# Sixteen matmuls on constants per image in the first attention block of a fused vision-text network

### Which function is being tuned?

```python
def reference(x, txt, ...):                       # 32 images
    h = tok(x, ...)                               # 5 shifted copies, patches of 16x16, layernorm, matmul to 192
    h = concatenate([h, txt], axis=1)             # (32, 81, 192)
    h = h + attn(layernorm(h), w_qkv, w_proj, b_proj)        # block 0
    return h + ffn(layernorm(h), ...)             # block 1 and the experts

def attn(x, w_qkv, w_proj, b_proj):
    q, k, v = split(x @ w_qkv.T)                  # 12 heads of 16
    p = softmax(q @ k.T * 16 ** -0.5)
    return (p @ v) @ w_proj.T + b_proj

def ffn(x, ...):
    x = x + attn(layernorm(x, ln1_g, ln1_b), qkv_w, proj_w, proj_b)
    t = layernorm(x, ln2_g, ln2_b).reshape(-1, 192)
    top_val, top_idx = top_k(t @ gate_w.T + gate_b, 2)
    ...                                           # sum of 2 experts: gelu(t @ w1.T + b1) @ w2.T + b2, weighted
    return x + out
```

### What was edited?

A tile of ones (`dense`, 128 x 384 in 16 bits) is written once by GpSimd. In block 0 TensorE multiplies it, 256 columns at a time, into the first bank of `ps_s` or into `ps_q`, whose contents have been read by then and are written anew by the next real matmul. There are sixteen such matmuls per turn: four ahead of the transposed scores, two ahead of the queries and keys, two ahead of the scores, four ahead of the output products and four behind them. Some waits change places, so that a bank is free when the added matmuls write it and they come ahead of the other waits: the wait for `aT_ready` comes behind that for `o_ready`, `v_ready` ahead of the projection, `qk_ready` behind `p_ready`, and `p_lo_ready` and `v_ready` behind `parts_ready`. Block 1 has none of these matmuls, but has the same order of waits.

```diff
--- before.py
+++ after.py
@@ -61,7 +61,7 @@
 EARLY = IMAGES - 4
 ATTN_LOADS = 16 * (4 * BLOCKS + 1)
 EPS = 1e-5
-CONSTS = 6
+CONSTS = 7
 ROUTE_LOADS = 8
 SLOTS = 4
 W1_SIZE = 2 * CHUNKS * HIDDEN
@@ -96,6 +96,7 @@
         minus_one = sb("minus_one", [128, 1])
         eps = sb("eps", [128, 1])
         tick = sb("tick", [1, 1])
+        dense = sb("dense", [128, 128 + 256], F16)
 
 
         gain = sb("gain", [KE, SHIFTS * CENTER_CHUNKS + HALO_CHUNKS])
@@ -511,6 +512,7 @@
             nc.gpsimd.memset(half[:, :], -0.5).then_inc(consts, 1)
             nc.gpsimd.memset(tick[:, :], 0.0).then_inc(ticked, 1)
             nc.gpsimd.memset(minus_one[:, :], -1.0).then_inc(consts, 1)
+            nc.gpsimd.memset(dense[:, :], 1.0).then_inc(consts, 1)
             nc.gpsimd.memset(eps[:, :], EPS).then_inc(consts, 1)
             pool.wait_ge(ident_zero, 1)
             nc.gpsimd.affine_select(out=ident[:, :], in_=ident[:, :], compare_op=ALU.not_equal, fill=1.0,
@@ -1200,7 +1202,7 @@
         @block.tensor
         def _(pe):
             pe.wait_ge(small_in, 48)
-            pe.wait_ge(consts, 5)
+            pe.wait_ge(consts, 6)
 
             def offset(s, c, first=False):
                 at = shift_chunk(s, c)
@@ -1249,6 +1251,10 @@
 
             parts = [(w, x, c) for c in range(CHUNKS) for w in range(2) for x in range(2 - w)]
 
+            def keep_busy(block, bank, count):
+                for _ in range(count if block == 0 else 0):
+                    pe.matmul(bank[:, 0:256], dense[:, 0:128], dense[:, 128:384], start=True, stop=True)
+
             def step(block, n, p, known):
                 base = block * IMAGES
                 q = 1 - p
@@ -1265,6 +1271,7 @@
                                             ident[0:SEQ, 0:SEQ])
                     last.then_inc(aT_ps, 1)
                 if runs(known, 1):
+                    keep_busy(block, ps_s[:, 0], 4)
                     pe.wait_ge(qm_ready, n + base)
                     for g, r in heads():
                         of_head = slice(SLOT * r, SLOT * (r + 1))
@@ -1283,9 +1290,10 @@
                                             ident[0:SEQ, 0:SEQ])
                     last.then_inc(oT_ps, 1)
                 if runs(known, 0):
-                    pe.wait_ge(aT_ready, n + base + 1)
                     if known is None or known + base >= 2:
                         pe.wait_ge(o_ready, n + base - 1)
+                    keep_busy(block, ps_q, 2)
+                    pe.wait_ge(aT_ready, n + base + 1)
                     for a in range(2):
                         for g in range(GROUPS):
                             for i, (w, x, c) in enumerate(parts):
@@ -1293,6 +1301,9 @@
                                                  w_qk16[:, block, w, c, a, g, :], aT[:, p, x, c, :],
                                                  start=(i == 0), stop=(i == len(parts) - 1))
                     last.then_inc(qk_ps, 1)
+                if runs(known, 0):
+                    if known is None or known + base >= 1:
+                        pe.wait_ge(v_ready, n + base)
                 if runs(known, 2):
                     pe.wait_ge(oT_ready, n + base - 1)
                     for i, (x, w, c) in enumerate(parts):
@@ -1301,16 +1312,15 @@
                                          start=(i == 0), stop=(i == len(parts) - 1))
                     last.then_inc(pr_ps, 1)
                 if runs(known, 0):
-                    if known is None or known + base >= 1:
-                        pe.wait_ge(v_ready, n + base)
                     for i, (x, w, c) in enumerate(parts):
                         last = pe.matmul(ps_v[0:SEQ, 0:DIM], aT[:, p, x, c, :], w_v16[:, block, w, c, :],
                                          start=(i == 0), stop=(i == len(parts) - 1))
                     last.then_inc(v_ps, 1)
                 if runs(known, 0):
-                    pe.wait_ge(qk_ready, n + base + 1)
                     if known is None or known + base >= 1:
                         pe.wait_ge(p_ready, n + base)
+                    keep_busy(block, ps_s[:, 0], 2)
+                    pe.wait_ge(qk_ready, n + base + 1)
                     for g, r in heads():
                         last = pe.matmul(ps_s[0:SEQ, r, g * SEQ:(g + 1) * SEQ],
                                          hi[SLOT * r:SLOT * r + HEAD, p, 0, g, :],
@@ -1339,13 +1349,13 @@
                     if not runs(known, 1):
                         continue
                     if j == 0:
-                        pe.wait_ge(p_lo_ready, n + base)
-                        pe.wait_ge(v_ready, n + base)
-
                         if known is None or known < IMAGES:
                             pe.wait_ge(parts_ready, n + base + 1)
                         else:
                             pe.wait_ge(parts_ready, base + IMAGES)
+                        keep_busy(block, ps_q, 4)
+                        pe.wait_ge(p_lo_ready, n + base)
+                        pe.wait_ge(v_ready, n + base)
                     h = ROWS * g + r
 
                     pe.matmul(ps_q[0:SEQ, h * AV:(h + 1) * AV], p_hi[:, q, r, g, :], values[:, q, h, :],
```

### Where does the old version spend its time?

One profiled execution on the slowest core, in us unless ns is written; L12 is line 12 of the kernel. 1 busy time (PEld: TensorE's weight loads), 2 busy tenths in 40 slices (PEclk: granted clock), 3 DMA queues, 4 the chain that ended last, 5 costly groups with the idle time before them and its releaser, 6 DMA issues.

```text
span 1060.6 us, 28763 instructions
## 1 busy us (share of the span) xinstructions
PE 863.3 (81%) x10148; PEld 774.3 (73%) x10149; DVE 707.1 (67%) x2286; ACT 468.0 (44%) x918; POOL 454.8 (43%) x801
## 2 busy tenths in 40 slices
PE   7863887788799995687889888888962799999993
PEld 7863776777688885576777777777861699999993
DVE  6494767676766665368887888878875356556561
ACT  1141335343533332445555555555542265555552
POOL 1021543434344335434645656556564043434343
PEclk9985555555555555556555555555555699999997
DMA  8971111211100000000000000001004033333332
GB/s 272 244 182 36 42 59 45 81 53 45 52 0 0 0 1 1 1 2 7 15 28 10 14 28 12 12 10 31 13 11 142 29 50 58 49 55 49 56 51 25
DMA packets 30154, 49.61 MB, mean 47 GB/s; under 512 B 5585, under 2 KB 22548, under 8 KB 30076
## 3 DMA queue, kind: packets, MB, share of 16 engines
q1 hardware_dynamic: 17431, 37.83, 12.7%
q0 software_dynamic: 11136, 9.55, 6.5%
q10 hardware_dynamic: 1541, 1.62, 0.5%
HBM read 34.26 MB, written 13.50 MB: 45 GB/s over the span
## 4 chain that ended last, share of the span: by engine, by line
PE 37%; issue 23%; POOL 20%; DVE 11%; DMA 4%; ACT 2%; SPq 1%; POOLq 1%; DVEq 0%; ACTq 0%
PE ps_s L1412 10%; POOL p_lo L573 10%; PE ps_q L1292 6%; PE ps_q L1427 4%; PE ps_o L1427 3%; POOL routed L634 3%; DVE mpad L1044 2%; PE ps_o L1300 2%; PE ps_v L1307 2%; POOL rstd_s L609 1%; PE ps_a L1336 1%; PE ps_v L1208 1%; POOL stream L618 1%; DVE qm L1063 1%; DMA pixT<-in_pixT 1%
## 5 line engine op out<-in xcount | busy, mean ns | idle before, releaser
L573 POOL TENSOR_TENSOR p_lo<-probs,p_hi 81x243 f16<-81x243 f32 x256 | 164.7, 674 | 183.4 <-ACT probs L738 182.4
L1292 PE MATMUL ps_q<-aT,w_qk 96*128 96x81 f16 x2304 | 169.5, 271 | 40.6 <-DVE aT L987 26.4
L1292 PEld LDWEIGHTS ps_q<-aT,w_qk 96*128 96x128 f16 x2304 | 158.3, 145 | 52.7 <-DVE aT L987 29.8
L1412 PE MATMUL ps_s<-xs,w 97*128 97x256 f16 (+1 forms) x1008 | 121.1, 280 | 6.7 <-DVE xs L1165 4.8
L1412 PEld LDWEIGHTS ps_s<-xs,w 97*128 (+1 forms) x1008 | 99.9, 100 | 23.7 <-issue 8.7
L1351 PE MATMUL ps_q<-values,p_hi 81*81 81x33 f16 x768 | 107.5, 221 | 8.1 <-POOL p_lo L573 4.2
L1351 PEld LDWEIGHTS ps_q<-values,p_hi 81*81 81x81 f16 x768 | 102.8, 169 | 12.6 <-issue 5.3
L1353 PE MATMUL ps_q<-values,p_lo 81*81 81x17 f16 x768 | 105.5, 209 | 0.0
L1353 PEld LDWEIGHTS ps_q<-values,p_lo 81*81 81x81 f16 x768 | 100.3, 171 | 0.0
L1169 DVE TENSOR_TENSOR hs<-h,hs 128x512 f16<-128x512 f32 x84 | 55.4, 685 | 64.4 <-ACT hs L800 64.4
L649 POOL DMA_INDIRECT out<-ys,picked x56 | 87.0, 1553 | 17.9 <-issue 17.7
(11 more groups left out here) (220 smaller groups left out, 1917.5 us busy)
## 6 DMA issues: line engine op xcount, KB each, us to landing
w_whole<-in_e SPq DMA_DIRECT2D x16, 576.0 KB
pixT<-in_pixT SPq DMA_DIRECT2D x16, 392.0 KB, 9.1
pix<-in_pix SPq DMA_DIRECT2D x16, 360.0 KB
picked<-routed SPq DMA_DIRECT2D x28, 194.0 KB, 2.4
w_center<-in_w_center SPq DMA_DIRECT2D x5, 576.0 KB, 6.7
out<-stream SPq DMA_DIRECT2D x4, 486.0 KB
routed<-padding SPq DMA_DIRECT2D x9, 194.0 KB, 5.2
w_qk<-in_qk SPq DMA_DIRECT2D x2, 576.0 KB
```

The source lines that it names most:

```text
L573: last = tt(p_lo[:, p, r], probs[:, r], p_hi[:, p, r], ALU.subtract)
L1292: last = pe.matmul(ps_q[:, (a * GROUPS + g) * SEQ:(a * GROUPS + g + 1) * SEQ], w_qk16[:, block, w, c, a, g, :], aT[:, p, x, c, :], start=( ...
L1412: last = pe.matmul(bank[:, m * WIDE:(m + 1) * WIDE], w1[0:k, bass.ds(first + at, 128)], xs[0:k, p, x, c, :], start=(i == 0), stop=(i == le ...
```

### What were the times without the change?

| | |
|---|---|
| time, median of 3 runs | 1064.34 us (1062.1 to 1064.68) |
| the profiled execution | 1062.44 us, span 1060.6 us |
| mean granted clock of TensorE | 0.662 of full speed |
| busy: TensorE, DVE, ScalarE, GpSimd | 863.3, 707.1, 468.0, 454.8 us |
| queries and keys of block 0 on TensorE | from 94.5 to about 405 us |

### What happened to the run time?

The edit cost 0.76% of the run time.

| | time, median | ratio to before, 95% interval |
|---|---|---|
| before, beside it | 1064.51 us (6 runs) | |
| changed | 1070.57 us (1067.91 to 1075.35, 6 runs) | 1.0076 (1.0051 to 1.0101) |

The changed kernel is slower by 0.8% by the ratio, about 8 us (the two medians lie 6 us apart), where 4% faster was forecast. Its profiled execution took 1070.25 us, with a span of 1068.4 us and a mean granted clock of 0.719, up from 0.662. In the two traces block 0, from its first query matmul to that of its last image, took 307.7 us before and 314.8 us after, and block 1 345.0 and 344.7 us.

A forecast was written before the change was run, and what follows sets the result against it. TensorE at 1.2 GHz was taken to bound block 0, 9.16 us per image. With full clock held some 70% of the time, images average about 7.8 us, saving 1.3 us x 32 = 41 us: 1024 us, range 985 to 1065.

The forecast's parts named there:

- The price of a matmul: Block 0, each added 256-column matmul: about 0.213 us at 1.2 GHz (3.4 us per image), about 0.11 us at 2.4 GHz.
- The direction of the clock: Block 0: the additions make the sparse stretch around the output products denser, so full clock is held some 70% of the time.
- The forecast's own break-even: Block 0: gain and price of the added matmuls balance where full clock is held about 45% of the time.
- The image at full clock: Block 0: TensorE's 6.0 us of the chain become about 3.2, four additions stay (0.4 us): 6.8 us per image.
- All images taken as alike: Block 0: one image's chain, 9.16 us at 311 to 320 us, stands for all; savings per image are multiplied by 32.
- The moved waits cost nothing: The changed order of TensorE's waits was forecast to add no time.
- What the mechanism is worth where it holds: Block 0: full clock held throughout saves 2.3 x 32 = 75 us, giving 990 us.
- The strongest counter-case of the forecast: Block 0: clock stays near half, saturated TensorE pays 3.0 x 32 = 96 us, 1160 us; chance of slower 0.21.

### Why was the prediction wrong?

The cause of the measured outcome: the sixteen matmuls per image bought full clock for only part of block 0, and what it gave back where it helped was used up by their price where it was not granted. While the experts' weights are split, every other one of images 4 to 19 carries that work too; images 20 to 30 are a quiet stretch without it. Of the eight images between those that carry weights, three took 7.51 us at full clock and three took 11.64 us at the lower clock, against 9.13 us before. The new order of the waits then put about 0.5% on top: with the order alone, and no matmul added, the kernel took a ratio of 1.0048 (1.0029 to 1.0067), and with all of the change 1.0076 (1.0051 to 1.0101). The matmuls' own balance is thus about +0.3%, or 3 us, which these intervals can't tell from nothing, where the forecast had -41 us. The single traces put more of the loss on the matmuls (block 0 took 307.7 us before, 308.7 with the order alone and 314.8 with all of the change), so how the loss divides between the two is not settled.

Point by point:

- **The price of a matmul: right.** Forecast was 0.213 us at 1.2 GHz and 12.1 us for an image at that clock, measured 0.21 us and 11.64 us, against 9.1 us before. At 2.4 GHz about 0.11 us was forecast and 0.11 measured, though the row it was read from, 17 in 2.03 us, gives 0.12. The Trainium skill, "TensorE: Matmul & The Clock Gate", section "Wait — 56ns, not 53.3ns?", gives the columns over 1.2 GHz, or over 2.4 GHz and about 2.5 ns more; an estimate by that page is 213 and 109 ns for 256 columns, and the trace agrees: four took 0.85 and 0.44 us.
- **The direction of the clock: right, its share wrong, and this is the largest part of the miss.** It was forecast that full clock would be held for 70% of the time. The mean granted clock was 0.69 in images 4 to 19 and 0.80 in images 20 to 30; with levels of 0.5 and 1.0 that is 38% and 60%. The forecast's own break-even, 45%, lies between the two (its image times of 6.8 and 12.1 us give 41% rather). An estimate from those image times: at the measured shares these 27 images save about 7 us, where 70% gives 35 us. Why sixteen did not hold the clock is open, but the count alone does not decide it: 28 matmuls per image held 1.00 over all of images 20 to 30, and sixteen with eight of them moved ahead of the output products held 0.91 there and took 91.3 us, against 100.0 before. The Trainium skill, "TensorE: Matmul & The Clock Gate", Part 1, says that the default state is throttled and that activity releases the throttle. The trace agrees in direction, 1.00 with 28 matmuls and 0.80 with sixteen; yet one image with TensorE busy for all of its 11.60 us stayed at 0.50.
- **The image at full clock: wrong by 0.7 us.** Forecast was 6.8 us with four additions on the chain; measured 7.5 us. Ten stood on the chain in the trace, which is an estimated 0.65 us more at 0.11 us each. But the chain had changed as well: for 2.4 us between the queries and the maximum it ran through ScalarE and DVE, where the forecast had TensorE's projection, values and scores at half their time. So the 0.7 us is not shown to be the price of the ten. Moving eight of them from around the transposed scores to ahead of the output products did not take them off the chain: 7.6 us.
- **All images taken as alike: wrong.** The saving of 2.3 us was multiplied by 32, from a chain read at 311 to 320 us, in the quiet stretch. Eight of images 4 to 19 carry the split of the experts' weights. They took 12.39 us before, 12.24 us at a mean clock of 0.86, and 12.04 us at 1.00 with 28 matmuls per image: full clock saved 0.35 us there, because by the trace TensorE waits for ScalarE's copies and DVE's subtractions of the weights, 2.5 and 3.0 us in a row. At a clock of 0.54 they took 12.97 us with the additions. The wait also reached the image behind it: with 28 matmuls per image the granted clock fell during or right behind each of these eight waits, the images between ran at 0.71 to 0.82 and took 9.56 to 10.74 us instead of 9.13, and images 4 to 19 took 177.6 us at a mean clock of 0.88, longer than the 171.2 without any. With eight of the sixteen matmuls moved, images 4 to 19 had the same mean clock of 0.69 as with the change and took 191.0 us instead of 175.7; there full clock fell mostly on the images that carry weights, and the new places cost something too.
- **The moved waits cost nothing: wrong.** The order alone cost 0.3 to 0.7%; the tile of ones alone gave 0.9989 (0.9970 to 1.0008). Where those 5 us go is open: no single wait in the trace has them.
- **What the mechanism is worth where it holds: right in kind.** With 28 matmuls per image and those from image 20 on alone, the kernel took 1057.28 us, ratio 0.9944 (0.9919 to 0.9968), with the order's cost in it. The eleven images of the quiet stretch took 89.2 us instead of 100.0.

The strongest counter-case of the forecast, a clock that stays near half and 1160 us, did not come either. The outcome lay between the two cases because the clock did: it alternated between the levels from image to image.

### What carries over to other kernels?

In this kernel a matmul added for the clock's sake was paid for in every image that ran at the lower level, and repaid only in images that ran at the higher one and that TensorE bounded; read the granted clock per image, not as a mean, and count only those images. Before multiplying the saving of one image by all of them, look for those that carry other work: here the images with the weights' split took 12.0 us at full clock with 28 additions and 12.4 us mostly at half clock with none, and behind their waits the clock fell again, so that the next image paid for its additions too. Take such a change apart also for what came with it: the order of waits that made room for the matmuls cost about 0.5%, and the matmuls' own balance, about 0.3%, lies within the noise.

### What did the hardware show that was not expected?

- Adding work took time away: twelve further matmuls per image (28 for 16) brought the ratio to before from 1.0076 to 0.9980, as the granted clock in images 20 to 30 went from 0.80 to 1.00 and the images from 9.2 us to 7.95 us.
- The same mean clock, 0.69 over images 4 to 19, went with 175.7 us in the change and with 191.0 us when eight of its matmuls were moved; in images 20 to 30 the move did the opposite, 91.3 us at 0.91 instead of 101.1 us at 0.80.
- In the quiet stretch before, TensorE counted as busy for 93.65 of 100.0 us, and the mean clock was 0.53. With the sixteen matmuls an image with TensorE busy for 11.60 of 11.60 us ran at 0.50 throughout.
